# Recurrence in eight state slots, scanned and multiplied in place; readout by 32-column strips; head mean taken out of weights and first states

### What does this kernel compute?

```python
r = (xr @ Wr.T); k = (xk @ Wk.T); v = (xv @ Wv.T); g = silu(xg @ Wg.T)      # as (b, l, h, 8)
w = exp(-exp(time_decay + tanh(xw @ td_w1) @ td_w2))
s0 = state[:, 2:10].reshape(b, h, 8, 8)
def step(s, rkvw):
    a = k_t[..., :, None] * v_t[..., None, :]
    out = einsum('bhi,bhij->bhj', r_t, u * a + s)
    return a + w_t[..., :, None] * s, out
og = out.reshape(b, l, h, 8)
m = og.mean(-1, keepdims=True); va = ((og - m) ** 2).mean(-1, keepdims=True)
og = ((og - m) / sqrt(va + 1e-5)).reshape(b, l, e) * gn_w + gn_b
x1 = x + og * g @ Wo.T
```

### What does the change do?

The inputs of the scan, its outputs and their products with the receptances now share one tile of eight slots, `SA`; scan and product are done in place. The steps run in sets of four that take four state columns of one half of the channels. ScalarE puts the first states of four slots in place with one copy (`first_states`). The readout is done once for four steps: four products, each with a 128x32 selection of heads, each into its own 32 partitions of the readout bank, so output rows are now ordered by place in the head and then by head, and `Wg`, `Wo` and the group norm's vectors are reordered for it on the host. The head mean isn't taken off by the readout constant: VectorE takes it off the value weights once (`center_value_weights`) and off the first states once a group (`center_states`). The bonus term of both halves of the channels accumulates in one bank. The reciprocal deviations lie with 32 heads times 4 token tiles on the partitions, so they need no transposition and no copy before they are spread. The value parts are gathered by 6 DMAs a group, not 12.

```diff
-        aS = sb("aS", [P, 2, GB, L])
-        Sr = sb("Sr", [P, 3, GB, L])
-        pr = sb("pr", [P, 2, GB, L])
+        SA = sb("SA", [P, 2 * Q, GB, L])
...
             def read_state(g, t):
                 pool.wait_ge(d_sc, g * NST + t + 1)
                 if t == 0:
                     pool.wait_ge(a_r, g * 2 + 2)
-                    pool.wait_ge(p_rd, g * NST)
-                if t >= 2:
-                    pool.wait_ge(p_rd, g * NST + t - 1)
-                eng.tensor_tensor(pr[:, t % 2, :, :], Sr[:, t % 3, :, :], rT[:, t // 8, :, :], MUL).then_inc(q_pr, 1)
+                at = SA[:, t % (2 * Q), :, :]
+                eng.tensor_tensor(at, at, rT[:, (t // Q) % 2, :, :], MUL).then_inc(q_pr, 1)
...
+            def first_states(g, k):
+                jh, h = divmod(k, 2)
+                act.wait_ge(d_s0, g + 1)
+                if k >= 2:
+                    act.wait_ge(p_rd, g * 4 + k - 1)
+                else:
+                    act.wait_ge(p_rd, g * 4)
+                at = Q * (k % 2)
+                eng.activation(SA[:, at:at + Q, :, 0], s0t[:, h, :, Q * jh:Q * jh + Q].rearrange("p b j -> p j b"),
+                               ACT.Copy).then_inc(a_s0, 1)
...
-                    act.wait_ge(p_rg, c + 1)
...
-                    eng.activation(cb[0:H, 0, :, :], bank[RGB][0:H, :].rearrange("p (b l) -> p b l", l=L), ACT.Copy).then_inc(a_rg, 1)
...
                         eng.activation(thg[:, h, :], b(GTB[h]), ACT.Tanh, scale=0.5).then_inc(a_th, 1)
+                    for k in range(2):
+                        first_states(a, k)
                 if c is not None:
                     act.wait_ge(p_s, c * NST)
...
                     if r is not None and t == 9:
                         half_out(r, 0)
+                    if r is not None and t in (6, 10):
+                        first_states(r, t // Q + 1)
...
             def recur(g, t):
-                h, j = divmod(t, 8)
+                h = (t // Q) % 2
                 n = g * NST + t
-                eng.tensor_copy(aS[:, t % 2, :, 0], s0t[:, h, :, j]).then_inc(d_s0, 1)
+                at = SA[:, t % (2 * Q), :, :]
+                if t % Q == 0:
+                    dve.wait_ge(a_s0, g * 4 + t // Q + 1)
                 dve.wait_ge(p_vr, n + 1)
-                eng.tensor_tensor(aS[:, t % 2, :, 1:L], b(t % 2, "time")[:, :, 0:L - 1], kT[:, h, :, 0:L - 1], MUL).then_inc(d_a, 1)
+                eng.tensor_tensor(at[:, :, 1:L], b(t % 2, "time")[:, :, 0:L - 1], kT[:, h, :, 0:L - 1], MUL).then_inc(d_a, 1)
                 if t == 0:
                     dve.wait_ge(a_w, g * 2 + 2)
-                    dve.wait_ge(q_pr, g * NST)
-                if t >= 3:
-                    dve.wait_ge(q_pr, n - 2)
                 dve.wait_ge(d_a, n + 1)
-                dve.wait_ge(d_s0, n + 1)
                 fl = "p b l -> p (b l)"
-                eng.tensor_tensor_scan(Sr[:, t % 3, :, :].rearrange(fl), wS[:, h, :, :].rearrange(fl),
-                                       aS[:, t % 2, :, :].rearrange(fl), 0.0, MUL, ADD).then_inc(d_sc, 1)
+                eng.tensor_tensor_scan(at.rearrange(fl), wS[:, h, :, :].rearrange(fl), at.rearrange(fl), 0.0, MUL, ADD).then_inc(d_sc, 1)
+
+            def center_states(g):
+                dve.wait_ge(ld_s, g * 16 + 16)
+                s0 = s0t[:, :, :, :].rearrange("p h b j -> p (h b) j")
+                eng.tensor_reduce(ssum[:, :], s0, AX.X, ADD).then_inc(d_ss, 1)
+                dve.wait_ge(d_ss, g + 1)
+                eng.scalar_tensor_tensor(s0, ssum[:, :].unsqueeze(2).to_broadcast([P, 2 * GB, S]), -1.0 / S, s0, MUL, ADD).then_inc(d_s0, 1)
+
+            def center_value_weights():
+                dve.wait_ge(ld_w, 64)
+                for kh in range(2):
+                    eng.tensor_reduce(wsum[:, kh, :], W("Wv", kh).rearrange("p (a h j) -> p h a j", a=2, j=Q), AX.XY, ADD).then_inc(d_ws, 1)
+                for kh in range(2):
+                    dve.wait_ge(d_ws, kh + 1)
+                    for a in range(2):
+                        w = W("Wv", kh, a * P, P).rearrange("p (h j) -> p h j", j=Q)
+                        eng.scalar_tensor_tensor(w, wsum[:, kh, :].unsqueeze(2).to_broadcast([P, H, Q]), -1.0 / S, w, MUL, ADD).then_inc(d_wv, 1)
...
-                        eng.tensor_tensor(uv[:, h, :], b(UB[h]), vT[:, h, :, :].rearrange("p b l -> p (b l)"), MUL).then_inc(d_uv, 1)
-                    dve.wait_ge(ld_s, a * 16 + 16)
+                        eng.tensor_tensor(uv[:, h, :], b(UB), vT[:, h, :, :].rearrange("p b l -> p (b l)"), MUL).then_inc(d_uv, 1)
+                    center_states(a)
...
-            def gather(g, t):
-                h, j = divmod(t, 8)
-                if j == 0:
-                    pe.wait_ge(d_uv, g * 2 + h + 1)
-                    if h == 0:
+            def gather(g, k):
+                jh, h = divmod(k, 2)
+                if h == 0:
+                    pe.wait_ge(d_uv, g * 2 + jh + 1)
+                    if jh == 0:
                         pe.wait_ge(a_hT, g * 2)
                     else:
                         pe.wait_ge(a_sq, g * 2 + 1)
-                    mm(b(RO), C(C_CEN), uv[:, h, :], start=True, stop=False)
-                pe.wait_ge(q_pr, g * NST + t + 1)
-                i = mm(b(RO, "time"), C(C_S + j), pr[:, t % 2, :, :], start=False, stop=(j == 7))
+                    mm(b(RO), C(C_PV), uv[:, jh, :], start=True, stop=False, skip_group_check=True)
+                pe.wait_ge(q_pr, g * NST + Q * k + Q)
+                for j in range(Q):
+                    i = mm(bank[RO][H * j:H * j + H, :], Ct[:, C_SEL + H * h:C_SEL + H * h + H],
+                           SA[:, Q * (k % 2) + j, :, :].rearrange("p b l -> p (b l)"), start=False, stop=(h == 1), skip_group_check=True)
                 i.then_inc(p_rd, 1)
-                if j == 7:
-                    pe.wait_ge(p_rd, g * NST + t + 1)
-                    pe.nop().then_inc(p_o, 1)
...
-                    pe.wait_ge(a_sd, c + 1)
-                    for t in range(NT):
-                        i = nc.tensor.transpose(bank[RGB][0:H, t * P:(t + 1) * P], rg[:, t, :], C(C_ID))
-                    i.then_inc(p_rg, 1)
...
-                        mm(b(UB[h], "time"), C(C_SUM), zt[:, h, :, :], start=True, stop=True).then_inc(p_us, 1)
+                        i = mm(b(UB, "time"), C(C_SUM + h), zt[:, h, :, :], start=(h == 0), stop=(h == 1))
+                    i.then_inc(p_us, 1)
...
-                    if r is not None and 2 <= t < NST + 2:
-                        gather(r, t - 2)
+                    if r is not None and t in (5, 9, 13, 17):
+                        gather(r, t // Q - 1)
```

More of the change, by code:

```diff
@@ L36 @@
 VI = {n: i for i, n in enumerate(VECS)}
[L40 to L43, removed]
+C_ID, C_PV, C_SUM, C_SPR, NCONST = 0, 1, 2, 4, 8
+C_SEL = NCONST * P
+C_AVG = C_SEL + 2 * H
+C_ALL = C_AVG + H
 NPART, PQ = 3, 32
@@ L49 @@
 NCONSTS, NSET = 7, 8
+Q = 4
 NROW = 3 * E + KVH * S
@@ L111, in xattn_kernel @@
         uv = sb("uv", [P, 2, T])
-        aS = sb("aS", [P, 2, GB, L])
-        Sr = sb("Sr", [P, 3, GB, L])
-        pr = sb("pr", [P, 2, GB, L])
+        SA = sb("SA", [P, 2 * Q, GB, L])
+        ssum = sb("ssum", [P, 2 * GB])
+        wsum = sb("wsum", [P, 2, H])
         oc = sb("oc", [P, 2, T])
@@ L117, in xattn_kernel @@
         hid = sb("hid", [P, NT, E])
-        vs = sb("vs", [P, NT, H])
-        vi = sb("vi", [P, NT, H])
-        rg = sb("rg", [P, NT, H])
+        vs = sb("vs", [P, P])
+        vi = sb("vi", [P, P])
+        rg = sb("rg", [P, P])
         cb = sb("cb", [P, 2, GB, L])
@@ L169, in xattn_kernel @@
         KEY, XA, H1, TD1, TD2, VB, KB, RB, GTB, UB = (
-            (2, 3), (0, 1), (0, 1), 2, (3, 0), (1, 2), (3, 0), (1, 2), (3, 0), (1, 2))
-        VAL, OTB, VAR, W1B, RGB, SPR, WOB, XB, FKB, FRB, FVB, HTB, QB = (
-            6, (4, 5), 7, (4, 5), 7, (6, 7), (4, 5), (6, 7), (4, 5), (6, 7), (4, 5), (6, 7), (4, 5))
+            (2, 3), (0, 1), (0, 1), 2, (3, 0), (1, 2), (3, 0), (1, 2), (3, 0), 1)
+        VAL, OTB, VAR, W1B, SPR, WOB, XB, FKB, FRB, FVB, HTB, QB = (
+            6, (4, 5), 7, (4, 5), 6, (4, 5), (6, 7), (4, 5), (6, 7), (4, 5), (6, 7), (4, 5))
         VR, SCB, PTB, OB, RO = (0, 1), (2, 3), (4, 5), 6, 7
@@ L245, in gather_parts @@
                         sp.wait_ge(p_xT[0], g * 2 + 2)
[L246 to L249, removed]
+                    for jh in range(2):
+                        sp.dma_start(vst[jh][PQ * i:PQ * i + PQ, :, :], part[i][:, jh * T:(jh + 1) * T]).then_inc(ld_vst, 16)
             load_x(0)
@@ L265, in _ @@
             gather_parts(0)
-            sp.wait_ge(d_s0, NST)
+            sp.wait_ge(a_s0, 4)
             load_s(1)
@@ L276, in _ @@
                 load_x(g + 1)
-                sp.wait_ge(d_s0, g * NST)
+                sp.wait_ge(a_s0, g * 4)
                 load_s(g)
@@ L442, in half_out @@
             def half_out(g, h):
-                act.wait_ge(p_o, g * 2 + h + 1)
+                act.wait_ge(p_rd, g * 4 + 2 * h + 2)
```

(75 more changed lines are left out.)

23 lines of the change are left out of this document (11 added, 12 removed).

### Where does the old version spend its time?

One profiled execution on the slowest core, in us unless ns is written; L12 is line 12 of the kernel. 1 busy time (PEld: TensorE's weight loads), 2 busy tenths in 40 slices (PEclk: granted clock), 3 DMA queues, 4 the chain that ended last, 5 costly groups with the idle time before them and its releaser, 6 DMA issues.

```text
span 641.2 us, 7265 instructions
## 1 busy us (share of the span) xinstructions
PE 527.9 (82%) x2168; PEld 320.4 (50%) x2168; DVE 434.5 (68%) x814; ACT 229.9 (36%) x393; POOL 244.8 (38%) x256
## 2 busy tenths in 40 slices
PE   1798769899888799899878798899878797588983
PEld 0233124455465565455556564454555565357972
DVE  3446996843999937854999937854999916526741
ACT  2041015174323335274323343274323313255531
POOL 1133550432545510545554510545554510163442
PEclk9878899799999979799999998799999977698985
DMA  9301001010000001012000101012000001000000
GB/s 331 125 9 42 0 4 66 2 29 20 1 1 1 32 22 34 0 35 81 1 1 2 33 22 33 0 41 74 1 0 1 0 16 34 0 33 1 2 1 33
DMA packets 9745, 18.63 MB, mean 29 GB/s; under 512 B 1712, under 2 KB 6128, under 8 KB 9712
## 3 DMA queue, kind: packets, MB, share of 16 engines
q1 hardware_dynamic: 8624, 14.85, 7.1%
q10 hardware_dynamic: 1088, 3.41, 1.4%
HBM read 13.01 MB, written 2.10 MB: 24 GB/s over the span
## 4 chain that ended last, share of the span: by engine, by line
PE 41%; DVE 33%; issue 15%; ACT 5%; POOL 3%; DMA 1%; DVEq 1%; SPq 0%; POOLq 0%; ACTq 0%
PE bank L898 16%; PE bank L908 9%; DVE aS L679 6%; DVE xm L699 5%; DVE aS L677 5%; DVE Sr L688 5%; DVE nmx L704 4%; PE bank L1105 2%; PE bank L987 2%; ACT qd L577 2%; POOL xm L353 2%; PE bank L919 2%; PE bank L891 2%; DMA rowt<-rows 1%; PE bank L946 1%
## 5 line engine op out<-in xcount | busy, mean ns | idle before, releaser
L347 POOL TENSOR_TENSOR pr<-Sr,rT 128x512 f32<-128x512 f32 x64 | 81.2, 1268 | 134.9 <-DVE Sr L688 134.9
L987 PEld LDWEIGHTS bank<-Vd,xm 128*128 128x128 f32 x512 | 66.8, 201 | 69.7 <-issue 66.2
L454 ACT ACTIVATE xm<-xm 128x512 f32<-128x512 f32 x64 | 40.3, 630 | 158.3 <-POOL xm L353 158.3
L987 PE MATMUL bank<-Vd,xm 128*128 128x18 f32 x512 | 68.5, 268 | 33.2 <-DVE On L713 32.3
L688 DVE TENSOR_TENSOR_SCAN Sr<-wS,aS 128x512 f32<-128x512 f32 x64 | 87.8, 1371 | 5.7 <-DVE aS L679 0.8
L946 PE MATMUL bank<-pr,Ct 128*128 128x512 f32 x128 | 71.7, 644 | 9.8 <-POOL pr L347 9.8
L353 POOL TENSOR_TENSOR xm<-xm,nmx 128x512 f32<-128x512 f32 x64 | 66.6, 1041 | 27.7 <-DVE nmx L704 26.0
L966 PE MATMUL bank<-kd,qd 128*128 128x256 f32 x256 | 68.8, 392 | 4.9 <-ACT qd L577 4.3
L898 PE MATMUL bank<-xm,Wt 128*128 128x512 f32 (+1 forms) x144 | 67.8, 612 | 2.4 <-DVE tj L666 2.4
L329 POOL TENSOR_TENSOR xm<-tj,xs 128x512 f32<-128x512 f32 x24 | 27.7, 1177 | 110.1 <-DVE tj L666 89.3
L966 PEld LDWEIGHTS bank<-kd,qd 128*128 128x128 f32 x256 | 47.4, 192 | 16.6 <-ACT qd L577 8.2
(11 more groups left out here) (125 smaller groups left out, 774.7 us busy)
## 6 DMA issues: line engine op xcount, KB each, us to landing
xt<-x SPq DMA_DIRECT2D x5, 512.0 KB, 3.4
ct<-ctxT SPq DMA_DIRECT2D x4, 512.0 KB, 3.3
hid<-x SPq DMA_DIRECT2D x4, 512.0 KB, 3.5
Wt<-wpack ACTq DMA_DIRECT2D x1, 1856.0 KB, 12.5
out<-x SPq DMA_DIRECT2D x3, 512.0 KB, 2.7
Wt<-wpack ACTq DMA_DIRECT2D x1, 1024.0 KB, 7.4
mt<-mask SPq DMA_DIRECT2D x8, 128.0 KB, 2.7
xn<-sx SPq DMA_DIRECT2D x16, 64.0 KB, 2.3
```

The lines of the kernel that those rows point to most:

```text
L347: eng.tensor_tensor(pr[:, t % 2, :, :], Sr[:, t % 3, :, :], rT[:, t // 8, :, :], MUL).then_inc(q_pr, 1)
L987: m = mm(bank[OB][:, 18 * i:18 * i + 18], PTs[:, t % 2, 2 * i:2 * i + 2, :].rearrange("p k s -> p (k s)"), Vd[:, bb, 2 * h + i % 2, :, :]. ...
```

### What were the times without the change?

| | before |
|---|---|
| median of three runs | 641.13 us |
| span of the profiled execution | 641.2 us |
| PE busy | 527.9 us (82%) |
| DVE busy | 434.5 us (68%) |
| ACT busy | 229.9 us (36%) |
| POOL busy | 244.8 us (38%) |

### What was expected?

VectorE was taken to bound the steps of the middle three stages. 641 - 30.6 (steps) - 1 (recurrence alone) - 3 (reciprocal deviations) + 10.8 (late queries) + 2 (bursts) = 619 us, range 607 to 633.

### What happened to the run time?

The edit saved 3.4% of the run time.

| | before | after |
|---|---|---|
| median | 643.22 us (638.55 to 645.87, 4 runs) | 620.83 us (619.75 to 621.77, 4 runs) |
| ratio to before | | 0.9661, 95% interval 0.9606 to 0.9716 |
| span of the profiled execution | 641.2 us | 618.9 us |
| PE busy | 527.9 us | 487.2 us |
| DVE busy | 434.5 us | 411.7 us |

The account below looks back on a forecast made before the run.

Parts of the forecast that it names:

- one small copy less on VectorE: Late steps of the three middle stages: 4.35 us falls to about 3.55 without VectorE's copy; 30.6 us gained with the early steps.
- The first steps of a stage: First four steps of each middle stage: the copy costs 0.17 us there; its removal gains 0.15 us a step.
- Why 8 elements took 0.86 us: Late steps: VectorE's copy seems to wait for GpSimd's 1.04 us subtraction of the maxima and ends with it.
- The late queries: Between stages: query copies wait for VectorE's centring; the first mask addition comes 3.6 us later, three times, 10.8 us lost.
- The readout's bursts: Four readout products in a burst: 0.5 us for each of nine bursts, 4.5 us, halved to 2 us lost for possible overlap.
- The prediction's way to the other side: Serial bursts delay values, probabilities and the next spread by 4 us, twelve times, on top of late queries: 655 us.
- The stage with the recurrence alone: That stage gains 1 us, as the copy is short there and the scan then meets GpSimd more.
- The reciprocal deviations: They lose a transposition and a copy: 1 us gained in each of three stages.
- the large term: The copy's removal from VectorE's steps in the three middle stages: 10.2 us a stage, 30.6 us gained.
- the largest loss: The late query copies between stages: 3.6 us three times, 10.8 us lost.

### Why the prediction came out right, and where its terms were off

**The main cause is one small copy less on VectorE.** In the middle stages, where the attention of one group and the recurrence of the next run as sixteen steps, VectorE works without a gap from the fifth step on, and in each late step its copy of 8 first states a partition took 0.86 us. Without it a late step fell from 4.35 to 3.53 us, and first to last maximum from 63.4 to about 54 us in each of three stages: 28.4 us with the waits behind the bursts inside, against 30.6 us for three stages of sixteen steps, less 2 us for the bursts, in the prediction. Both directions were run. With that copy moved to ScalarE in the kernel before, and nothing else changed, the time was 613.25 us, a ratio of 0.9519; that is more than the whole change gained (0.9661). With the copy put back on VectorE in the changed kernel, the steps were 4.37 us again and the ratio 1.0268. The first steps of a stage were forecast to gain 0.15 us each, and the second and third gained 0.06 us at most: the scan grew from 1.50 to 1.58 us there and took up the time.

**Why 8 elements took 0.86 us: right, as far as it went.** The prediction read from the timeline that the copy waits for GpSimd's subtraction of the maxima and ends with it. With a maximum of the column with itself in its place, the operation took 0.86 us as well (ratio 0.9953), so it isn't a matter of copies. With the copy behind the product from PSUM, it took 0.28 us and the late step 3.82 us (ratio 0.9778).

**The late queries: foreseen, 10.8 us forecast, 11.8 measured.** ScalarE's query copies were put behind a copy that waits for VectorE's centring. From the end of VectorE's last product of part one, uv, to the first mask addition it takes 5.9 us, where it took 2.0. With the queries put first the time was 615.52 us (ratio 0.9531) and that distance 3.0 us. Two errors inside this term nearly cancel: the query copies start 0.9 us after uv's end, not the 1.7 us of the forecast, but TensorE had idled for 4.79 us, and the first scores then took 2.08 us at a granted clock of 0.50, not 1.10.

**The readout's bursts: 2 us allowed, about 1 measured; the price of serial bursts was wrong in its parts.** The four strips run side by side (eight matmul records in 1.06 us), and VectorE waited for averages only once in two of the three stages, 0.55 us each. The allowance of 0.5 us for a serial burst was much too small, though: with the same products at full width, VectorE waited 2.85 us behind one burst, and the kernel took 648.31 us (ratio 1.0048). I had taken two steps of buffers for slack, but the averages of each step stand behind the burst in TensorE's queue. The prediction's way to the other side had twelve bursts of 4 us on top of the late queries and gave 655 us; its own terms add up to 665, and the run with full-width products puts a burst at 2.3 us (27.6 us over twelve). That 655 lies near 648.31 is luck. So the strips repay what the sets of four cost; they gain nothing on the kernel before, which spread the same products over the steps and had room for them.

**The stage with the recurrence alone: forecast 1 us faster, measured no faster.** From the last uv to the last scan it took 39.2 us before and 39.7 after. The scan there overlaps GpSimd's product of the step before and ends 1.1 us after it whether the copy stands ahead of it or not: it grew from 1.69 to 1.82 us as the copy's 0.14 us went. TensorE's granted clock in this stage was 0.52, where it was 0.87; with only the copy moved to ScalarE, and the full-width products kept, it was 0.75. The first two stretches, before and after (start and end, their length, then busy us of PE, PEld, DVE, ACT and POOL with counts, PEclk, DMA share, GB/s):

```profile
57.13:96.34 39.21, 27.00 (x58) 8.54 (x59) 37.35 (x51) 3.04 (x6) 19.00 (x15) 0.87 0.01 2
```

```profile
58.32:98.01 39.69, 19.44 (x53) 4.93 (x54) 38.46 (x36) 3.86 (x10) 18.98 (x15) 0.52 0.01 2
```

The next part one took 2 us longer. Of these, 1.3 us lie in its first four products, which took 3.14 us and had taken 1.88; the granted clock was 0.73 over those 7 us and 1.00 before. But with full-width products in bursts this part one took 3 us longer, at 1.00 in its first 7 us, so the clock isn't the only thing that lengthens it, and the rest stays open.

**The reciprocal deviations: forecast 3 us, seen only in part.** From the reciprocals to their first use it took 7.9 us before and 8.3 after in the first such stage, 11.2 and 11.0 in the second, 13.2 and 11.0 in the third, 6.3 and 6.2 in the last: VectorE had other work in between, so the transposition and the copy mostly weren't in the way. In the last, VectorE's wait of 1.0 us for TensorE ahead of the second of its two products there is gone. What shortened the third was not tried.

**What the sum owes to luck.** The prediction had no term for the stretch from the last maximum to the reciprocals, and the three stages are 7.3 us shorter there. In two of three, TensorE had run at a granted clock of 0.62 in the kernel before and ran at 1.00 after (2.6 and 2.8 us). In the one between them, VectorE had stood idle for 2.97 us as the loop over the later groups began its second pass, on nothing that the profile shows, and stood 0.41 us after. Neither hangs on the length of the steps. With a maximum in place of the copy, and steps as long as before, the last maximum to the last average took 9.3 to 9.9 us, and with the copy moved to ScalarE 9.1 to 9.3, where the two slow stages of the kernel before took 11.5 and 11.7. The idle time there was 2.90 to 2.92 us in all three rebuilds of the kernel before, the one with the copy on ScalarE too, and in the changed kernel with the copy put back. What sets either was not tried.

The profile for one of the two slow stretches, first the kernel before and then the changed one, with the columns as above:

```profile
226.00:235.00 9.00, 9.00 (x29) 5.19 (x27) 2.67 (x7) 1.71 (x3) 2.31 (x2) 0.62 0.12 37
```

```profile
226.30:235.20 8.90, 7.89 (x44) 4.85 (x44) 1.62 (x8) 4.13 (x7) 1.08 (x2) 1.00 0.11 29
```

In sum, the large term and the largest loss were both read from the right rows, and they give the direction and most of the size. That the time came within 2 us of the forecast of 619 us is luck as well. The steps and bursts came out as forecast (28.4 us gained, 28.6 forecast); the late queries cost 1.0 us more; the time up to the second stage's last uv came out 4.7 us worse (3.7 us longer, where 1 us less was forecast); what is left outside these stretches gained 2.1 us, where the reciprocal deviations were to gain 3. These are 6.8 us to the bad, and the 7.3 us for which the prediction had no term made up for them.

### What carries over to other kernels?

Where VectorE sets the pace, look for tiny operations on SBUF whose duration has nothing to do with their size, and look at what GpSimd does at that moment. Where an operation ends together with GpSimd's time and again, suspect that it waits for it, and try it on ScalarE or behind an operation that reads PSUM. Try that one move alone before rebuilding what stands around it: here it was worth 4.8%, and the rebuilding gave 1.4% of it back, most of it by the late queries (the changed kernel with the queries first stands at 0.9531, against 0.9519 for the move alone). When work is gathered into a burst on an in-order engine, count what stands behind the burst in its queue, not only the buffers, and don't put an engine's copies that feed another one behind a wait for a third.

### What did the runs show of the hardware?

- VectorE's operation on 8 elements a partition, all in SBUF, is held until GpSimd's 1.04 us operation ends: 0.86 us beside it, 0.14 to 0.17 us clear of it, a copy or a maximum alike. Products that read one input from PSUM run beside it in their usual 0.67 us. A scan that overlaps GpSimd's operation takes 1.5 to 1.8 us, where it takes 1.22 clear of it, and ends 1.1 us after GpSimd's.
- Four matmuls of 128x32 weights and 512 f32 columns, into four strips of 32 output partitions, take 1.06 us together; four of 128x128 weights take 3.76 us at a granted clock of 0.96, and one takes 1.02 at 1.00. The readout's busy time was 20.1 us with strips and 65.8 us without. The Trainium skill's "TensorEngine Tiling (Array Packing)", section "Key Properties", says that tiles can execute loads and matmuls in parallel; the trace agrees, 3.5 times as fast here.
- TensorE's granted clock differed between kernels in the same stage, where VectorE and GpSimd set the pace. In the stage with the recurrence alone it was 0.87 of the full 2.4 GHz in the kernel before and 0.52, about the lower level of 1.2 GHz, in the changed kernel, where TensorE, with strips, was busy for 19.4 us of 39.7. With full-width products in each step and only VectorE's copy gone it was 0.75 (30.0 us of 39.2). The stage took 39.2 to 39.7 us in all three, so the low clock cost nothing to speak of there.
